# A decoder of twelve sub-layers on eight cores: one load wait shortened, one layer's helper work re-ordered, one layer's additions and loads re-timed

## The chip, the cores and the metric

The kernel runs on the eight cores of one Trainium2 chip, one sequence of 112 rows per core; the cores exchange nothing. The metric is the device time in microseconds (us) of the slowest core. Names used below: PE or TensorE multiplies matrices (PEld loads its weights), DVE or VectorE, ACT or ScalarE and POOL or GpSimd work on rows, and SP or SyncE only issues transfers (DMAs). Every engine runs its own instruction list in order and waits for others by semaphores.

## The reference, cut to what matters

`x` has shape (8, 112, 512). Four layers L0 to L3 each add an attention, a cross-attention and a feed-forward part to `x`, each fed by a layer norm of `x`. What the change touches:

```python
# L0: mLSTM attention, plain cross-attention, and an NF4 feed-forward (weights quantised in blocks of 64)
# L1 attention: differential attention; L1 cross-attention: a decayed summary of the context, the same for all rows
summary = jnp.mean(proj, axis=1, keepdims=True); y = Z + summary
# L1 feed-forward: ternary weights
s = 1.0 / jnp.clip(jnp.mean(jnp.abs(wf)), EPS, None)
return (jnp.clip(jnp.round(wf * s), -1.0, 1.0) / s).astype(w.dtype)
h = jax.nn.silu(bit_linear(x, w_gate)) * bit_linear(x, w_up)
# L2 cross-attention: latent attention, softmax over 375 context rows, 16 heads, then out @ W_o
# L2 feed-forward: eight factor matrices, summed
mixed = jnp.einsum('btd,rde->bte', x, factors) / math.sqrt(rank) + bias
```

## The kernel before

The layers run one after the other; each is one block of five hand-written instruction lists, with a barrier between blocks. Weights live in one SBUF arena whose places are reused, so a load often has to wait until an older tenant is done. Nothing is scheduled by a program: the order is the order in the code.

**L0.** The constants (`ident`, `mhalf`, `ones`, `late`, `eye8`, `early`, `flip`) are fetched by ACT's own DMA queue while SP's queue fetches `x` and the first NF4 weights. Semaphore `loaded` counts the first three constants, `loaded_late` the other four (16 each). DVE scales chunk 0 of the weights, waits for `loaded`, makes the bf16 constants, takes block maxima piece by piece (`block_maxima`; piece 4 is the first that needs the second weight matrix), and forms quantisation steps (`form`). `scale_sums(0)` sums the block scales, TensorE spreads the sum with `ones`, and `dequantized_scales(0)` uses it. TensorE then starts the projections of the L0 attention.

**L1.** Beside the attention, DVE, ACT and TensorE work on the three ternary matrices (gate 0, up 1, down 2, each 128 x 8192 f32): `abs_sums` (ACT, eighths) or `abs_sums_dve`, `total` (TensorE), `means`, `rounds` (DVE, quarters), `bounds` (ACT, quarters), `clips` (DVE, quarters, in the 16-bit type). The context summary of the cross-attention is a generator: each `next(summary)` emits its next step. On TensorE these steps are the weighing of the context rows (24 matmuls), `W_in`, a spread, and the two halves of `W_out`. The output `x` of the attention is followed by the summary's sum and norm (`l1_xattn`), and the feed-forward (`l1_ffn`) needs `q` (the rounded rows) and the clipped gate and up matrices. Its last products use the down matrix in two halves of eight chunks. SP loads `l1f_down` once the values are projected (`proj` 3), and at the end of L1, when matrix 2's last quarter is bounded, `l2x_wo`, the 4 MB output weights of L2's cross-attention.

**L2.** SP first issues the small tensors of the attention (`l2a_bqkv`, cosines, sines, `l2a_bo`) and of the context, then the cross-attention's weights, then four of the eight factor matrices (1 MB each). The other four reuse the buffers of factors 1 to 3, so each waits for an addition. DVE's first work on the projected queries waits for all four small tensors (`small_in` 64). In the cross-attention sixteen heads go in eight stages of two: scores (TensorE), scaling and maxima (DVE), exponentials (ACT), reciprocals and `shares` (DVE), products (TensorE). POOL adds factor r to factor 0, one instruction per factor, from the moment the rotated queries are there. The output product with `l2x_wo` follows the stages, and the feed-forward uses the summed factor.

## Time and profile before

| | us |
|---|---|
| median of 3 runs (583.01 to 583.18) | 583.02 |
| profiled execution, its own time | 580.02 |
| its span on the slowest core (core 5); all cores 568.9 to 578.2 | 578.2 |
| PE busy | 458.2 (79%) |
| DVE busy | 317.7 (55%) |
| ACT busy | 253.3 (44%) |
| POOL busy | 78.8 (14%) |

The span runs from the first to the last instruction of a core; the profiled execution's time is 1.8 us more, and the median 3.0 us above that. Positions below are in us from the span's start. In core 5 L0 ends near 204, L1 near 315, L2 near 470.

### The profile page before, as it was taken

To read this page: it belongs to the slowest core of one execution; us is meant where nothing else is said; L and a number is where in the kernel's file an instruction comes from. 1 tells how busy PE (TensorE), PEld (TensorE's weight loads), DVE (VectorE), ACT (ScalarE), POOL (GpSimd) and SP (SyncE) were. 2 spreads that over 40 slices of the span, in tenths; PEclk is the share of its full clock that TensorE was granted. 3 is DMA by queue.
4 is the path that set the end of the run, shared out by engine and by line. 5 is a ranking of instruction groups with operands and counts; after the bars stand their busy time and mean duration, and the time that the engine had idled before them with its cause. 6 is when DMAs were issued, how large, how long until landed. Compare 5 with 4: busy or idle time off the path is not lost. (4 is left out here: it accounts for less than half of the span.)

```text
span 578.2 us, 7624 instructions; the slowest of 8 cores (568.9 to 578.2 us)
## 1 busy us (share of the span) xinstructions
PE 458.2 (79%) x2895; PEld 277.0 (48%) x2895; DVE 317.7 (55%) x703; ACT 253.3 (44%) x422; POOL 78.8 (14%) x46
## 2 busy tenths in 40 slices
PE   0499999899998976845436966895899969989884
PEld 0054454354447733522223346483577446774752
DVE  2788999989844535587694057236542127240113
ACT  0773593766678613669764013032334001660110
POOL 0211213231100000001040000069500000000000
PEclk9999989999999969558577876797899999999999
DMA  8753000003004069962503999026920099560000
GB/s 243 235 177 117 3 4 1 6 1 149 1 0 177 27 200 342 325 211 92 198 1 129 276 282 330 28 74 207 299 61 1 1 329 341 165 236 1 0 1 16
DMA packets 13125, 76.44 MB, mean 132 GB/s; under 512 B 4545, under 2 KB 5305, under 8 KB 8192
## 3 DMA queue, kind: packets, MB, share of 16 engines
q1 hardware_dynamic: 12254, 75.62, 40.0%
q8 instruction: 23, 0.38, 0.3%
q10 hardware_dynamic: 834, 0.33, 0.3%
q14 instruction: 14, 0.11, 0.1%
HBM read 75.51 MB, written 0.43 MB: 131 GB/s over the span
## 5 line engine op out<-in xcount | busy, mean ns | idle before, releaser
L115 POOL TENSOR_TENSOR row_rstd<-row_rstd,const_mhalf 112x1 f32<-112x1 f32 x12 | 6.6, 549 | 359.3 <-DVE row_rstd L123 359.3
L806 PE MATMUL psum<-weights,l0f_ident 128*128 128x512 bf16 x225 | 52.0, 379 | 0.9 <-DVE weights L639 0.9
L884 ACT ACTIVATE l0f_signs<-weights,l0f_threshold 128x1024 bf16<-128x1024 bf16 (+1 forms) x45 | 45.6, 1098 | 2.0 <-POOL weights L584 2.0
L884 ACT ACTIVATE weights<-weights,l0f_threshold 128x1024 bf16<-128x1024 bf16 x40 | 42.4, 1143 | 4.6 <-POOL weights L584 4.6
L639 DVE TENSOR_SCALAR weights<-weights 128x1024 bf16<-128x1024 bf16 (+1 forms) x115 | 41.6, 426 | 2.7 <-PE psum L806 2.2
L584 POOL TENSOR_TENSOR weights<-weights,l0f_rscale 128x1024 bf16<-128x1024 bf16 (+1 forms) x16 | 29.6, 1847 | 91.0 <-DVE weights L639 61.3
L797 PE MATMUL psum<-l0f_signs,l0f_half_step 128*128 128x512 bf16 x85 | 22.1, 401 | 19.2 <-ACT l0f_signs L884 19.1
L806 PEld LDWEIGHTS psum<-weights,l0f_ident 128*128 128x128 bf16 x225 | 22.0, 98 | 27.7 <-DVE weights L639 1.6
L1967 POOL TENSOR_TENSOR weights<-weights 128x2048 f32<-128x2048 f32 x7 | 31.7, 4526 | 13.0 <-DVE l2a_qk L1940 12.5
L806 PE MATMUL psum<-l0f_steps,l0f_ident 128*128 128x512 bf16 x105 | 26.6, 394 | 3.3 <-DVE l0f_steps L639 3.3
L579 ACT COPY weights<-psum 128x512 bf16<-128x512 bf16 x33 | 25.5, 854 | 7.5 <-PE psum L568 7.5
L2073 ACT ACTIVATE l2a_bqkv<-l2a_bqkv,l2x_mx 112x375 f32<-112x375 f32 x16 | 9.6, 600 | 33.0 <-DVE l2x_mx L1947 33.0
L650 DVE SCALAR_TENSOR_TENSOR weights<-psum,l0f_deq 128x1024 bf16<-128x1024 f32 (+1 forms) x17 | 20.1, 1185 | 6.3 <-PE psum L806 6.3
L153 PE MATMUL psum<-weights,l2a_xnT 128*112 128x512 f32 x40 | 21.2, 688 | 2.1 <-ACT l2a_xnT L1765 0.7
L797 PEld LDWEIGHTS psum<-l0f_signs,l0f_half_step 128*128 128x128 bf16 x85 | 7.9, 100 | 31.0 <-issue 20.0
L1384 ACT ACTIVATE weights<-weights,round_bias 128x2048 bf16<-128x2048 f32 x11 | 22.0, 2001 | 0.8
L2027 PE MATMUL psum<-l2x_shares,l2a_bqkv 112*125 112x112 f32 x96 | 13.8, 298 | 10.0 <-DVE l2x_shares L1950 10.0
L147 PE MATMUL psum<-late,ident 112*112 112x448 bf16 x65 | 15.3, 386 | 6.3 <-PEq L592 2.6
L797 PE MATMUL psum<-weights,l0f_half_step 128*128 128x512 bf16 x80 | 20.3, 405 | 0.0
L639 DVE TENSOR_SCALAR l0f_steps<-weights 128x1024 bf16<-128x1024 bf16 (+1 forms) x55 | 19.8, 419 | 0.1
L660 DVE TENSOR_REDUCE l0f_scale<-weights 128x22 f32<-128x1408 bf16 (+2 forms) x12 | 19.2, 1599 | 0.6 <-PEq L2720 0.6
L2027 PEld LDWEIGHTS psum<-l2x_shares,l2a_bqkv 112*125 112x125 f32 x96 | 12.3, 206 | 14.2 <-DVE l2x_shares L1950 11.4
(485 smaller groups left out, 918.8 us busy)
## 6 DMA issues: line engine op xcount, KB each, us to landing
weights<-in_l2f_factors SPq DMA_DIRECT2D x8, 1024.0 KB, 14.8
weights<-in_l1f_gate SPq DMA_DIRECT2D x2, 2048.0 KB, 14.2
weights<-in_l1f_up SPq DMA_DIRECT2D x1, 4096.0 KB, 28.2
weights<-in_l1f_down SPq DMA_DIRECT2D x1, 4096.0 KB, 26.1
weights<-in_l2x_wo SPq DMA_DIRECT2D x1, 4096.0 KB, 18.6
weights<-in_l3a_wo SPq DMA_DIRECT2D x1, 4096.0 KB, 20.4
weights<-in_l0a_w SPq DMA_DIRECT2D x1, 3104.0 KB, 19.4
weights<-in_l3a_wqu SPq DMA_DIRECT2D x1, 3072.0 KB, 12.6
```

The source lines that it names most:

```text
L153: ins = pe.matmul(out, lhsT[:, c, :], rhs[:, c, :], start=first and c == 0, stop=last and c == chunks - 1)
L579: act.copy(dst, src).then_inc(s["moved"], 1)
L584: eng.tensor_tensor(raw_blocks[:, at, :], raw_blocks[:, at, :], rscale_blocks[:, at].unsqueeze(2).broadcast_to([P, at.stop - at.start, BLO ...
L639: dve.tensor_scalar(step[made % SLOTS][:, 0:width_of(q)].rearrange("p (k e) -> p k e", e=BLOCK), raw_blocks[:, blocks_of(q), :], least[k], ...
L650: dve.scalar_tensor_tensor(raw_blocks[:, at, :], code_sum[q % 2][:, 0:width_of(q)].rearrange("p (k e) -> p k e", e=BLOCK), LOWEST, deq_blo ...
L660: dve.tensor_reduce(scale_blocks[:, first:last], raw_blocks[:, first:last, :], AXX, ALU.max, apply_absolute_value=True).then_inc(s["scales ...
L797: ins = pe.matmul(code_sum[q % 2][:, c:c + 512], half_step[n][:], sign[(q * len(ACT_STEPS) + n) % SIGN_SLOTS][:, c:c + 512], start=n == 0, ...
L806: ins = pe.matmul(code_sum[q % 2][:, c:c + 512], ident16[:], step[made % SLOTS][:, c:c + 512], start=False, stop=last)
L884: act.activation(sign[made % SIGN_SLOTS][:, 0:width_of(q)], raw_blocks[:, blocks_of(q), :].rearrange("p k e -> p (k e)"), ACT.Sign, bias=t ...
L1384: act.activation(self.place(i, n), self.raw[i][:, self.part(n)], ACT.Relu, bias=self.g.round_bias[:, 1:2]).then_inc(self.s["bounded"], 1)
L1967: pool.tensor_tensor(g.factor[0][:], g.factor[0][:], g.factor[r][:], ALU.add).then_inc(g.factor_added, 1)
L2027: ins = pe.matmul(bank[first + n][0:KC, k * S:(k + 1) * S], sc[:, slots(j - 1).start + n, k * KC:(k + 1) * KC], shares[:, slots(j - 1).sta ...
```

## The change

1. L0: DVE waits for `ident` and `mhalf` alone before the constants are made; `ones` is now counted by `loaded_late`, and the wait for that (80, five tensors) stands before `scale_sums(0)`.
2. L1: DVE turns the values and finishes the first half of the softmax before it starts the second half; all four quarters of a `rounds` go together; the `clips` of matrix 0 move behind `q`; two of the eight sums of matrix 2 move from ACT to DVE; the last `rounds`, `bounds` and `clips` of matrix 2 are interleaved. TensorE emits the summary's steps earlier, runs six filler matmuls before `q`, and waits for the down matrix quarter by quarter. `l1f_down` is loaded at `diff` 2.
3. L2: POOL's seven additions become fourteen half additions, five of which wait for `shares` of stages 1, 2, 3, 4 and 8; `l2x_wo` is loaded behind the first four factors of L2 rather than at the end of L1.

```diff
-            dve.wait_ge(g.loaded, 48)
+            dve.wait_ge(g.loaded, 32)
...
             form(1)
+            dve.wait_ge(g.loaded_late, 80)
             scale_sums(0)
...
-            dve.wait_ge(g.loaded_late, 64)
...
-            if half:
+            if not half:
                 dve.wait_ge(s["proj"], 3)
                 dve.transpose(vT.rearrange("p t e -> p e t"),
...
-        for half in range(2):
-            t = tokens(half)
             dve.wait_ge(s["exps"], half + 1)
...
-        tern.rounds(dve, 0, range(0, 3))
+        tern.rounds(dve, 0, range(0, 4))
...
             if half:
                 ins.then_inc(s["proj"], 1)
+                next(summary)
             pe.wait_ge(s["turned"], 2)
...
-        next(summary)
-        next(summary)
...
             if not half:
+                next(summary)
                 tern.total(pe, 0)
...
-        tern.rounds(dve, 1, range(3, 4))
+        tern.abs_sums_dve(dve, 2, range(6, 7))
...
-        tern.clips(dve, 0, range(4))
...
+        tern.abs_sums_dve(dve, 2, range(7, 8))
+        dve.wait_ge(s["rstd"], 1)
         norm_rows(dve, g, 0, xn, s["xn"])
...
+        tern.clips(dve, 0, range(PARTS))
         tern.clips(dve, 1, range(PARTS))
...
-        tern.rounds(dve, 2, range(2, 3))
...
             if n == 0:
-                tern.rounds(dve, 2, range(3, 4))
+                tern.clips(dve, 2, range(0, 2))
+                tern.rounds(dve, 2, range(2, 3))
+        tern.rounds(dve, 2, range(3, 4))
...
+        pe.wait_ge(s["xn"], 1)
+        keep_clock(pe, g, bank[6], 6)
...
-        tern.abs_sums(act, 2, range(0, 6))
+        act.wait_ge(g.l1_sems["attn_y"], 1)
+        tern.abs_sums(act, 2, range(0, 2))
         act.wait_ge(s["q_turned"], 1)
...
-        tern.abs_sums(act, 2, range(6, 8))
+        tern.abs_sums(act, 2, range(2, 6))
...
-                sp.wait_ge(attn_sems["proj"], 3)
+                sp.wait_ge(attn_sems["diff"], 2)
                 load(sp, g, d, "l1f_down")
...
-                sp.wait_ge(tern_sems["bounded"], 12)
-                load(sp, g, d, "l2x_wo")
...
-                sp.wait_ge(g.factor_added, r - 3)
+                sp.wait_ge(g.factor_added, 2 * (r - 3))
...
+        stage = {(3, 0): 1, (3, 1): 2, (4, 0): 3, (4, 1): 4, (5, 0): STAGES}
         for r in range(1, 8):
             pool.wait_ge(g.factor_in[r], 16)
-            pool.tensor_tensor(g.factor[0][:], g.factor[0][:], g.factor[r][:], ALU.add).then_inc(g.factor_added, 1)
-            pool.wait_ge(g.factor_added, r)
+            for half in range(2):
+                if (r, half) in stage:
+                    pool.wait_ge(s["shares"], stage[(r, half)])
+                total, term = (g.factor[n][:, 2 * half:2 * half + 2, :] for n in (0, r))
+                pool.tensor_tensor(total, total, term, ALU.add).then_inc(g.factor_added, 1)
+            pool.wait_ge(g.factor_added, 2 * r)
...
                 xattn_factors(sp, range(0, 4))
+                load(sp, g, d, "l2x_wo")
                 sp.wait_ge(attn_sems["x_done"], 1)
...
-                for name in ("ident", "mhalf", "ones"):
+                for name in ("ident", "mhalf"):
                     act.dma_start(held[name][:], d[f"c_{name}"]).then_inc(g.loaded, 16)
-                for name in ("late", "eye8", "early", "flip"):
+                for name in ("ones", "late", "eye8", "early", "flip"):
                     act.dma_start(held[name][:], d[f"c_{name}"]).then_inc(g.loaded_late, 16)
```

**TensorE, L1 attention.** From the values' projection to the second total; L1084 and L1095 (L1082 and L1091 after) are the scores and the heads, 56 small matmuls a half; L1213, L1221 and L1222 (L1210, L1218, L1219 after) are the summary's first two steps; L1359 (L1355 after) is a `total`. Before:

```order
L1076 MATMUL psum<-weights,l1a_xnT 128x512 x2
L1084 MATMUL psum<-l1a_prod 32x32 x56
L1213 MATMUL psum<-l1s_wcol,ctx_rows 128x1 x12
L1221 MATMUL psum<-weights,l1s_memT 32x512 x4
L1222 MATMUL psum<-weights,l1s_wsum 32x512
L1095 MATMUL psum<-l1a_pool_prod,l1a_prod 32x16 x56
L1359 MATMUL psum<-l1t_asum,const_ones 128x8
L1095 MATMUL psum<-l1a_pool_prod,l1a_prod 32x16 x56
```

The same place after the change:

```order
L1073 MATMUL psum<-weights,l1a_xnT 128x512 x2
L1210 MATMUL psum<-l1s_wcol,ctx_rows 128x1 x12
L1082 MATMUL psum<-l1a_prod 32x32 x56
L1091 MATMUL psum<-l1a_pool_prod,l1a_prod 32x16 x56
L1218 MATMUL psum<-weights,l1s_memT 32x512 x4
L1219 MATMUL psum<-weights,l1s_wsum 32x512
L1355 MATMUL psum<-l1t_asum,const_ones 128x8
L1091 MATMUL psum<-l1a_pool_prod,l1a_prod 32x16 x56
```

The weighing of the context now stands ahead of the second half's scores, and `W_in` behind the first half's heads.

**VectorE, from the cross-attention's `x` to the clipped up matrix.** L1285 writes `x`, L1390 is a clip, L1433 writes `q` (L1282, L1386 and L1429 after). Before:

```order
L1285 SCALAR_TENSOR_TENSOR x_rows<-l1a_prod,l1x_st,x_rows 112x512
L134 BN_STATS row_six<-x_rows 112x6
L1390 TENSOR_SCALAR weights<-l1t_aside 128x2048
L1390 TENSOR_SCALAR weights<-weights 128x2048 x3
L121 BN_AGGR row_mv<-row_six 112x2
L123 TENSOR_SCALAR row_rstd<-row_mv 112x1
L129 TENSOR_SCALAR l1a_prod<-x_rows,row_mv,row_rstd 112x512
...
L1433 TENSOR_SCALAR l1a_prod<-l1a_prod 112x512
L1390 TENSOR_SCALAR weights<-weights 128x2048 x4
```

After the change:

```order
L1282 SCALAR_TENSOR_TENSOR x_rows<-l1a_prod,l1x_st,x_rows 112x512
L134 BN_STATS row_six<-x_rows 112x6
L1433 BN_AGGR row_mv<-row_six 112x2
L1434 TENSOR_SCALAR row_rstd<-row_mv 112x1
L1345 TENSOR_REDUCE l1t_asum<-weights 128x1
L129 TENSOR_SCALAR l1a_prod<-x_rows,row_mv,row_rstd 112x512
...
L1429 TENSOR_SCALAR l1a_prod<-l1a_prod 112x512
L1386 TENSOR_SCALAR weights<-l1t_aside 128x2048
L1386 TENSOR_SCALAR weights<-weights 128x2048 x7
```

The four clips of matrix 0 left the path to `q`, and one sum of matrix 2 (L1345) stands in the norm.

**SyncE, the border of L1 and L2.** Each row is a transfer. Before:

```order
L98 DMA weights<-in_l2a_wqk 128x4096
L98 DMA weights<-in_l2x_wo 128x8192
L2655 ISA x51
L1572 UNCONDITIONAL_BRANCH
L2141 UNCONDITIONAL_BRANCH
L1666 DMA l2a_bqkv<-in_l2a_bqkv 112x1536
L1667 DMA l2a_cos<-in_c_l2a_cos 112x32
L1668 DMA l2a_sin<-in_c_l2a_sin 112x32
L1669 DMA l2a_bo<-in_l2a_bo 112x512
```

After the change `in_l2x_wo` stands here, behind the factors:

```order
L98 DMA weights<-in_l2x_wqr 96x2048
L1922 DMA weights<-in_l2f_factors 128x2048 x4
L98 DMA weights<-in_l2x_wo 128x8192
L2106 DMA l2a_bo<-in_l2f_bias 112x512
L1922 DMA weights<-in_l2f_factors 128x2048 x4
```

## Rows read from the trace of the kernel before

**Rows 1.** Spans and mean granted TensorE clock, two of the cores.

```profile
core 4: 574.5 us, clock 0.891
core 5: 578.2 us, clock 0.895
```

**Rows 2.** Timeline, VectorE, core 5, start of L0: start, us, operation, [idle before, releaser].

```profile
16.75 0.23 DVE L702 CAST l0f_ident<-const_ident 128x128 bf16<-128x128 f32 x1 [8.45 <-DMA const_ones<-in_c_ones]
...
39.07 0.16 DVE L674 TENSOR_SCALAR l0f_mean<-psum 128x1 bf16<-128x1 f32 x1 [1.81 <-PE psum L815]
```

**Rows 3.** Timeline, VectorE, core 4, start of L0.

```profile
26.72 1.62 DVE L660 TENSOR_REDUCE l0f_scale<-weights 128x22 f32<-128x1408 bf16 x1 [1.23 <-DMA weights<-in_l0f_w]
...
31.87 0.28 DVE L667 TENSOR_REDUCE l0f_gsum<-l0f_grp 88x1 f32<-88x128 f32 x1
```

**Rows 4.** Timeline, TensorE, core 4, first projection of L0.

```profile
35.36 5.46 PE L153 MATMUL psum<-l0a_xnT,weights 128*8 128x112 f32 x48
```

**Rows 5.** Timeline, VectorE, core 5, first instruction of L1.

```profile
204.96 0.11 DVE L988 MEMSET l1a_xnT<- 128x64 f32 x1 [1.16 <-PEq L592]
```

**Rows 6.** Timeline, VectorE, core 4, first instruction of L1.

```profile
200.49 0.11 DVE L988 MEMSET l1a_xnT<- 128x64 f32 x1 [1.18 <-PEq L592]
```

**Rows 7.** Timeline, TensorE, core 5, L1 attention to the first projections of L2.

```profile
230.88 0.26 PE L1084 MATMUL psum<-l1a_prod 16*32 16x32 f32 x7 [4.28 <-issue]
231.07 5.20 PE L1213 MATMUL psum<-l1s_wcol,ctx_rows 125*128 125x1 f32 x24
...
251.08 0.39 PE L1095 MATMUL psum<-l1a_pool_prod,l1a_prod 32*32 32x16 f32 x12 [4.39 <-issue]
...
306.47 3.51 PE L1526 MATMUL psum<-weights,l1a_pool_prod 128*112 128x512 bf16 x8 [0.52 <-DVE weights L1390]
311.67 1.93 PE L1526 MATMUL psum<-weights,l1a_pool_prod 128*112 128x512 bf16 x8 [1.69 <-DVE weights L1390]
...
319.81 12.28 PE L153 MATMUL psum<-weights,l2a_xnT 128*112 128x512 f32 x24 [0.71 <-ACT l2a_xnT L1765]
```

**Rows 8.** Timeline, ScalarE, core 5, L1: the bounds and the first sum of matrix 2.

```profile
261.54 14.57 ACT L1384 ACTIVATE weights<-weights,round_bias 128x2048 bf16<-128x2048 f32 x7
276.02 1.04 ACT L1341 ACTIVATE l1a_wo<-weights 128x1024 f32<-128x1024 f32 x1
```

**Rows 9.** Timeline, VectorE, core 5, L1: clips of matrix 0, mean of matrix 2.

```profile
275.85 1.89 DVE L1390 TENSOR_SCALAR weights<-weights 128x2048 bf16<-128x2048 bf16 x3
...
287.75 0.17 DVE L1364 TENSOR_REDUCE l1t_mean<-psum 128x1 f32<-128x8 f32 x1 [3.51 <-PE psum L1359]
```

**Rows 10.** Transfers issued at 310 to 345, core 5: KB, us from issue to landing.

```profile
weights<-in_l2x_wo SPq DMA_DIRECT2D x1, 4096.0 KB, 18.6
...
l2a_bo<-in_l2a_bo SPq DMA_DIRECT2D x1, 224.0 KB, 15.7
```

**Rows 11.** Timeline, VectorE, core 5, L2 attention.

```profile
332.52 0.69 DVE L1681 TENSOR_TENSOR l2a_qk<-psum,l2a_bqkv 112x512 f32<-112x512 f32 x1 [15.50 <-DMA l2a_bo<-in_l2a_bo]
...
347.35 0.61 DVE L1692 TENSOR_REDUCE l2a_mx<-psum 112x4 f32<-112x448 f32 x1
```

**Rows 12.** Timeline, VectorE, core 4, L2 attention.

```profile
326.77 0.69 DVE L1681 TENSOR_TENSOR l2a_qk<-psum,l2a_bqkv 112x512 f32<-112x512 f32 x1 [11.21 <-DMA l2a_bo<-in_l2a_bo]
...
340.58 0.61 DVE L1692 TENSOR_REDUCE l2a_mx<-psum 112x4 f32<-112x448 f32 x1
```

**Rows 13.** Timeline, GpSimd, core 5, the factor additions.

```profile
381.32 32.15 POOL L1967 TENSOR_TENSOR weights<-weights 128x2048 f32<-128x2048 f32 x7 [12.50 <-DVE l2a_qk L1940]
```

**Rows 14.** Timeline, VectorE, core 5, L2 cross-attention: shares of stages 1, 7, 8, and the output.

```profile
395.14 4.72 DVE L1950 TENSOR_TENSOR l2x_shares<-const_ident,l2x_sums 112x224 f32<-112x224 f32 x1
...
433.81 0.39 DVE L1950 TENSOR_TENSOR l2x_shares<-const_ident,l2x_sums 112x224 f32<-112x224 f32 x1
...
438.72 0.39 DVE L1950 TENSOR_TENSOR l2x_shares<-const_ident,l2x_sums 112x224 f32<-112x224 f32 x1
...
460.75 0.69 DVE L1954 TENSOR_TENSOR x_rows<-x_rows,psum 112x512 f32<-112x512 f32 x1 [21.64 <-PE psum L2050]
```

More of the change, by code:

```diff
@@ L1017, in vector @@
                               ALU.subtract).then_inc(s["shifted"], 1)
-        for half in range(2):
-            t = tokens(half)
+            if not half:
+                dve.wait_ge(s["proj"], 3)
+                dve.transpose(vT.rearrange("p t e -> p e t"),
+                              bank[3][:, :].rearrange("p (h e) -> p e h", h=H).unsqueeze(2).broadcast_to([P, VD, 2, H])).then_inc(s["turned"], 1)
             dve.wait_ge(s["exps"], half + 1)
@@ L1043, in vector @@
         dve.tensor_tensor(square, rows, rows, ALU.mult).then_inc(s["square"], 1)
-        tern.rounds(dve, 0, range(3, 4))
         tern.abs_sums_dve(dve, 1, range(6, 8))
+        dve.wait_ge(s["wo_in"], 32)
+        x = g.x[:, 0, :]
+        link(dve.tensor_tensor(x, x, bo[:], ALU.add))
         dve.wait_ge(s["scales"], 2)
@@ L1048, in vector @@
         tern.means(dve, 1)
-        tern.rounds(dve, 1, range(0, 3))
+        tern.rounds(dve, 1, range(0, 4))
         dve.wait_ge(s["y"], 1)
@@ L1124, in scalar @@
             act.activation(e[:, tokens(half), :], e[:, tokens(half), :], ACT.Exp, scale=SCALE).then_inc(s["exps"], 1)
-        tern.abs_sums(act, 0, range(4, 6))
+            if not half:
+                tern.abs_sums(act, 0, range(4, 8))
+                next(summary)
         next(summary)
-        tern.abs_sums(act, 0, range(6, 7))
-        next(summary)
-        tern.abs_sums(act, 0, range(7, 8))
-        tern.abs_sums(act, 1, range(0, 6))
+        tern.abs_sums(act, 1, range(0, 5))
         act.wait_ge(s["heads"], 1)
@@ L1136, in scalar @@
         next(summary)
+        tern.abs_sums(act, 1, range(5, 6))
         act.wait_ge(s["square_sum"], 1)
@@ L1352, in total @@
     def total(self, pe, i):
-        pe.wait_ge(self.s["abs_sums"], (8, 14, 22)[i])
+        pe.wait_ge(self.s["abs_sums"], (8, 14, 20)[i])
         if i:
-            pe.wait_ge(self.s["abs_sums2"], 2)
+            pe.wait_ge(self.s["abs_sums2"], (0, 2, 4)[i])
             pe.wait_ge(self.s["means"], i)
@@ L1436, in vector @@
         link = Link(dve, s["dve_link"])
-        norm_scales(dve, link, g, s["var"], s["rstd"])
+        link(dve.bn_aggr(g.mv[:, 0, :], g.six[:, 0, :]))
+        dve.tensor_scalar(g.rstd[:, :, 0], g.mv[:, :, 1], LN_EPS, None, ALU.add).then_inc(s["var"], 1)
+        tern.abs_sums_dve(dve, 2, range(7, 8))
+        dve.wait_ge(s["rstd"], 1)
         norm_rows(dve, g, 0, xn, s["xn"])
@@ L1474, in vector @@
             if n == 0:
-                tern.rounds(dve, 2, range(3, 4))
+                tern.clips(dve, 2, range(0, 2))
+                tern.rounds(dve, 2, range(2, 3))
+        tern.rounds(dve, 2, range(3, 4))
         link(dve.tensor_scalar(hm[:, 4:5], hm[:, 0:1], mean[0:S, 2:3], 1.0 / 127, ALU.mult, ALU.mult))
-        tern.clips(dve, 2, range(PARTS))
+        tern.clips(dve, 2, range(2, PARTS))
         dve.wait_ge(s["y"], 1)
@@ L1521, in tensor @@
             chunks = range(n * IC // 2, (n + 1) * IC // 2)
[L1523 removed]
             pe.wait_ge(s["hT"], k + 1)
             for c in chunks:
+                if c % PARTS == 0:
+                    pe.wait_ge(tern_sems["tern"], 2 * PARTS + c // PARTS + 1)
                 ins = pe.matmul(bank[2][0:S, :], hT[:, c, :], tern_down[:, c, :], start=k == 0 and c == chunks.start,
@@ L1556, in scalar @@
                      bank[n][:].bitcast(BF16)[:, 0:8 * S].rearrange("p (c t) -> p c t", c=8)).then_inc(s["hT"], 1)
-        tern.bounds(act, 2, range(2, PARTS))
+            tern.bounds(act, 2, range(2 + n, 3 + n))
     return sync, vector, gpsimd, tensor, scalar, s
@@ L2120, in tensor @@
         turn_rows(pe, g, xn, bank[0], s["xn_turned"])
-        pe.wait_ge(g.factor_added, RANK - 1)
+        pe.wait_ge(g.factor_added, 2 * (RANK - 1))
         pe.wait_ge(s["xnT"], 1)
```

7 lines of the change are left out of this document (removed).

## The prediction

> **What bounds the kernel now.** I read the spans first [rows 1]: core 5 ends last at 578.2, core 4 at 574.5, with nearly the same granted clock. So the 3.7 us between them must be found as positions in the timelines, and an edit has to help both kinds of core to count in full. Two places part them. The first is the start. On core 5 VectorE sits idle for 8.45 us until the constant `ones` lands, and reaches the block-scale mean at 39.07 [rows 2]. On core 4 the wait for the constants is short; VectorE stands instead at the fourth block maximum until 26.72 for the second weight matrix, and its first projection starts at 35.36 [rows 3, 4]. The difference persists: L1 starts at 204.96 on core 5 and at 200.49 on core 4 [rows 5, 6], and 4.5 us is what parted them at the mean. Cores 1, 2 and 7 behave as core 5, cores 0, 3 and 6 as core 4. The second place is the start of L2: VectorE waits 15.50 us on core 5 and 11.21 us on core 4 for `l2a_bo`, a 224 KB tensor queued behind the 4 MB of `l2x_wo` [rows 10 to 12]. In L1 TensorE's order sets the attention [rows 7], ScalarE's bounds and the sum behind them the feed-forward's start [rows 8, 9]. In the L2 cross-attention I read the eight `shares`: an early one takes 4.72 us, the last two 0.39, and the early ones lie beside GpSimd's additions, 32.15 us for seven, 4.59 each [rows 13, 14].
>
> The sum is made against the profiled execution: its span is 578.2, its time 580.02. The median is 583.02. I subtract the change in the slowest core's span from the median.
>
> **L0, the wait for `ones`.** On core 5 the whole 8.45 us goes, but what comes next is the second weight matrix, which core 4 shows to land at 26.7 [rows 3]. After the change I expect every core to reach that point then. From there core 4's own rows give the rest: `form(1)` ends at 31.87 + 0.28 = 32.1 [rows 3], the sum, the TensorE spread and the mean follow at about 34.0. TensorE then starts at about 33.3 or a little later behind the mean in its order, in place of 35.36 on core 4 [rows 4], where the DVE steps between `ones` and the maxima were in the way: 2.1 earlier. On core 5, whose mean at 39.07 [rows 2] puts its projection at about 39.9, it is 6.7 earlier. Both land L1 at about 198.3 (200.49 − 2.1, 204.96 − 6.7 [rows 5, 6]). Bounds: core 4 gains 0 to 3, core 5 the 4.5 that levels it with core 4 up to the full 8.45. `loaded_late` now has `ones` too; those five tensors are small, issued at the same moment as before, and have until 32 to land; I cost this wait at nothing, and if they land later than that, each us costs one.
>
> **L1, −6.4.** The chain through the attention is TensorE's: scores, VectorE's softmax, heads. Before, the weighing stands between the second scores and the heads and takes 5.20 us for 24 records, with `W_in` behind it 1.94 [rows 7]. After, the weighing is ahead of the second scores and `W_in` behind the first heads. VectorE works in the first half's softmax while the weighing runs, so it is mostly covered. Bounds: nothing, if all of it only moves, or worse by 4.28 if a pause now falls into a wait; better by 5.20 if all is covered. I take half of the weighing, 2.6, and 1.0 for the `W_in` that is off the first heads: −3.6. The two idle stretches marked "issue", 4.28 and 4.39 us [rows 7], I leave where the instruction count puts them.
>
> The norm and `q`: the clips of matrix 0 leave, three of them 1.89 us together [rows 9], and one sum of VectorE enters, for which the nearest row is ScalarE's 1.04 [rows 8]. But ScalarE binds there: seven bounds in 14.57 us, then the first sum, 1.04 [rows 8], and the third mean waits 3.51 for TensorE behind them [rows 9]. With two of eight sums on VectorE, ScalarE saves 2 x 1.04 = 2.1; it loses about 1.6, my choice between 0 and the 3.51 of that wait, because it now turns `q` before four of the remaining sums. Net −0.5; bounds −2.5 to +1.
>
> The tail: the second eight down products wait 1.69 for a clip, and both groups take 3.51 and 1.93 [rows 7]: the first at the lower of the two clock levels (1.2 GHz), judged by the second's 1.93. With the last rounds and clips interleaved the sixteen run from about 305.8 and end near 311.3 instead of 313.6: −2.3; bounds 0 to −3.5. Sum of L1: −3.6 − 0.5 − 2.3 = −6.4. All ends together would be −11 to +5; three separate terms do not all fall to one side, so I use −9 to +3.
>
> **L2, start: −7.9 on core 5, −2.6 on core 4.** With `l2x_wo` away from ahead of it, `l2a_bo` no longer has 18.6 us of another's transfer before it [rows 10], and is there before TensorE has a product. Then the wait is TensorE's: it starts the projections at 319.81 and takes 12.28 for 24 matmuls [rows 7], a third of them for the queries, 4.1 evenly, up to 5.5 as the first ones run at the lower clock. VectorE would start at about 325.3, not 332.52 (core 5): 7.2 earlier, an idle of 15.50 − 7.2 = 8.3. On core 4 the idle goes from 11.21 to the same 8.3: 2.9 earlier. What is late next is the third projection. From L1681 to L1692 it now takes 347.35 − 332.52 = 14.83 on core 5 and 340.58 − 326.77 = 13.81 on core 4 [rows 11, 12]; I take 14.1 on both, hence −0.7 and +0.3. Bounds: the second and third projection could bind fully, which costs another 3.
>
> **L2, cross-attention: −9.2.** From the first to the last `shares` it is 438.72 − 395.14 = 43.58 us; the last stage takes 438.72 − 433.81 = 4.91, and seven such are 34.4 [rows 14]. GpSimd's additions end at 381.32 + 32.15 = 413.5 [rows 13], inside the first stages, so the 9.2 us are theirs. After, four halves (2.3 each) end at 390.5, ahead of the first shares; one half each follows shares 1 to 4, started just after the blocked instruction and done 2.3 us later, within a stage of 4.9; the last six (13.8 us) follow stage 8, where the output product and its wait cover 21.64 us [rows 14] and the feed-forward's norm is still to come. Bounds: 0 if the halves block other VectorE steps of the stages, −9.2 if none. I take −9.2, because outside `shares` the stage's VectorE steps are short and spaced. Here the trace shows 4.72 against 0.39 beside an addition of 4.59: the whole operation seems to be waited out. The Trainium skill, "SBUF — State Buffer", section "SBUF: two separate sides", says that the port pair which VectorE and GpSimd share is locked for one whole instruction and that the loser is blocked. The trace agrees with it (4.72 beside 4.59); by that rule a half addition can still cost what rival 2 below prices, and its sum would be nothing gained here, against 9.2 by the row of 0.39.
>
> **Sum.** Core 5: 578.2 − 6.7 − 6.4 − 7.9 − 9.2 = 548.0. Core 4: 574.5 − 2.1 − 6.4 − 2.6 − 9.2 = 554.2. The slowest core becomes one of core 4's kind, near 554.2, which is 24.0 less than 578.2. 583.0 − 24.0 = **559.0 us**.
>
> **The rivals.**
> 1. L1 gives nothing or loses 3. The weighing is 5.20 us ahead of the second scores, and VectorE may be done with the first softmax before them; with a 4.28 pause there too, the second half starts late [rows 7]. For it: in that stretch VectorE mostly waits for TensorE. Against: the same work goes from behind the scores, where it was waited for too. It gives 565.4 to 568.4; chance 0.12. The pauses stay in every case of my sum. The Trainium skill, "Advanced Engine Details and Errata", section "ISA Cache", puts a line of instruction memory at 256 instructions; if the pauses are such lines, they move with the code and none vanishes by reordering.
> 2. The halves still meet VectorE. Each of the four halves inside the stages takes 2.3 us; if each holds up a two-input step of VectorE in full, that is 4 x 2.3 = 9.2, all that was to be gained. For it: 4.72 beside an addition of 4.59 [rows 13, 14]. Against: a half starts right after `shares`, and a stage is 4.91 long, so it is over before the next `shares`. It gives 559.0 + 9.2 = 568.2; chance 0.08.
> 3. L0 levels the cores but does not help core 4's kind (the second matrix lands later, because the constants still compete with it, or another step fills the gap): 559.0 + 2.1 = 561.1. Chance 0.13.
> 4. More than forecast: L1 at its bound of −9 and the start of core 4's kind at −3: 559.0 − 2.6 − 0.9 = 555.5, and 552 if its second and third projection also come 3 earlier. Chance 0.08.
> 5. Slower than before: `l2x_wo`, 4 MB, now behind four factors, is not there when the output product wants it. That product starts no earlier than 460.75 − 21.64 = 439.1 now [rows 14], 415 with 24 us gained; the transfer must land after 439 for the kernel to be no faster. The transfers are issued near 310 to 345, and the 4 MB took 18.6 us [rows 10]; it would take seven like it in a row, (439 − 310) / 18.6, where some two stand ahead. Chance 0.02. The last six half additions have the same form: at 4.59 each instead of 2.3 they would be 27.5 us, 6 past the cover of 21.64 [rows 14], which is not enough to cross.
> 6. The change does not do what it says (the waits come back one by one elsewhere), no change of time: 0.02.
>
> **How the numbers follow.** The forecast, 0.55, has a range of its own of 555 to 565: the L1 term from −9 to −3, and the 3 us of the L2 start. The range for all cases reaches to 552 and to 568, which leaves out the upper ends of cases 1 and 2 and cases 5 and 6, some 0.12. Changes under 0.2% (1.2 us) can hardly be told from none. All cases but 5 and 6 are faster: 0.96; same 0.02; slower 0.02.
>
> **What would show it.** L0: L702 starts near 8.3, the fourth L660 waits for the weight transfer until about 26.7, the mean has no wait, and L988 starts near 198.3 on every core. L1: the pause stays "issue", about 4 us; `q` is little earlier, the first down product starts 1 to 2 us earlier relative to it, with no wait for a clip between its groups. L2: L1681 released by TensorE after about 8.3 us idle, not by a transfer; all L1950 at 0.39; fourteen additions of about 2.3; no wait of TensorE for `l2x_wo`, nor of the feed-forward for the last addition. It would be wrong if core 4's kind keeps its start, if the half additions still meet VectorE's two-input steps, or if the scores of L1's second half come later than before.

## The result and the profile after

The kernel is faster: the ratio to the kernel before is 0.9519, with a 95% interval of 0.947 to 0.9568, so 25 to 31 us of 583, around 28. The four runs were 551.58, 557.14, 565.19 and 577.04, median 561.16; the two longer ones had cores of one die at a clearly lower TensorE clock and are left out of the ratio, as such runs are in every ratio below. The profiled execution took 557.14. 559.0 with 552.0 to 568.0 was forecast, that is 4.1% less; 4.8% was measured.

The slowest core of the profiled execution is not of the kind that was forecast to be slowest. Spans and mean clock of four of its cores:

```profile
core 0: 555.3 us, clock 0.883
...
core 2: 543.2 us, clock 0.906
...
core 4: 547.5 us, clock 0.907
core 5: 546.5 us, clock 0.900
```

Cores 4 and 5 stood at 574.5 and 578.2 [rows 1] and were forecast at 554.2 and 548.0. Core 0 is last only through the end of the program, L3. TensorE alone, in two stretches of L3, core 0 and then core 2 (columns: stretch, length, busy time with count, granted clock, DMA share, GB/s):

```profile
510.00:520.00 10.00, 10.00 (x65) 0.72 0.00 0
530.00:540.00 10.00, 9.29 (x41) 0.81 0.00 0
```

```profile
510.00:520.00 10.00, 9.23 (x47) 1.00 0.00 0
530.00:540.00 10.00, 6.61 (x23) 1.00 0.00 0
```

From the output of L2's cross-attention to the end, cores 0 and 1 take 127.7 and 127.5 us, the other six 118.9 to 120.5. In the run of 551.58 core 0 spans 544.9. So I read the change in the means over the cores, stretch by stretch, each from one execution:

| mean of 8 cores, us | before | after | L0 alone | L1 alone* | load alone | POOL alone | L1 + load |
|---|---|---|---|---|---|---|---|
| start to L1 | 203.5 | 199.4 | 199.9 | 204.7 | 204.6 | 203.5 | 204.4 |
| L1, to its output `x` | 107.9 | 102.4 | 107.6 | 102.3 | 107.9 | 107.9 | 100.6 |
| to L2's first maxima | 29.3 | 22.0 | 29.9 | 33.1 | 24.0 | 29.5 | 22.0 |
| to the first shares | 47.8 | 48.4 | 48.3 | 48.2 | 47.4 | 48.3 | 48.3 |
| first to last shares | 43.5 | 33.0 | 42.4 | 43.5 | 43.5 | 33.0 | 43.5 |
| to the output's addition | 22.0 | 22.0 | 22.0 | 22.0 | 22.0 | 22.0 | 22.0 |
| to the end | 120.4 | 121.4 | 119.5 | 120.0 | 120.7 | 118.2 | 119.5 |

(* mean of cores 4 to 7: cores 0 and 1 ran at a mean clock of 0.87 and 0.86 in that execution. Before, these four cores have 108.1 and 30.6 in the second and third row.) The after column less the before column, taken before rounding: −4.1 − 5.5 − 7.4 + 0.7 − 10.5 + 1.0 = −25.8; the mean span fell from 574.4 to 548.6.

**Start of L0.** VectorE of core 5, the rows that answer to [rows 2, 3]:

```profile
7.99 0.22 DVE L702 CAST l0f_ident<-const_ident 128x128 bf16<-128x128 f32 x1
...
25.48 1.62 DVE L660 TENSOR_REDUCE l0f_scale<-weights 128x22 f32<-128x1408 bf16 x1 [1.13 <-DMA weights<-in_l0f_w]
...
33.61 0.16 DVE L674 TENSOR_SCALAR l0f_mean<-psum 128x1 bf16<-128x1 f32 x1 [0.85 <-PE psum L815]
```

The 8.45 us of waiting for `ones` are gone, the second weight matrix is what VectorE waits for, and the mean moved from 39.07 to 33.61. TensorE of core 4 around the first projection:

```profile
27.90 2.32 PE L797 MATMUL psum<-weights,l0f_half_step 128*128 128x512 bf16 x10
30.06 2.75 PE L806 MATMUL psum<-weights,l0f_ident 128*128 128x512 bf16 x11
32.65 1.03 PE L806 MATMUL psum<-l0f_steps,l0f_ident 128*128 128x512 bf16 x4
33.51 0.28 PE L815 MATMUL psum<-l0f_gsum,const_ones 88*128 88x1 f32 x2
33.66 1.02 PE L806 MATMUL psum<-l0f_steps,l0f_ident 128*128 128x512 bf16 x4
34.61 5.46 PE L153 MATMUL psum<-l0a_xnT,weights 128*8 128x112 f32 x48
```

It starts at 34.61, only 0.75 earlier than in [rows 4], with no idle time ahead of it: TensorE works through dequantising matmuls given earlier. L1 starts at 200.09 on core 4 and 199.86 on core 5, where it was 200.49 and 204.96 [rows 5, 6]: the cores are level, as forecast, but 1.8 and 1.6 us later than forecast.

**L1.** TensorE of core 5, for [rows 7]:

```profile
226.16 0.59 PE L1082 MATMUL psum<-l1a_prod 16*32 16x32 f32 x28 [1.87 <-issue]
...
234.65 0.41 PE L1091 MATMUL psum<-l1a_pool_prod,l1a_prod 32*32 32x16 f32 x16 [6.58 <-issue]
...
241.76 0.40 PE L1091 MATMUL psum<-l1a_pool_prod,l1a_prod 32*32 32x16 f32 x12 [0.97 <-issue]
242.09 2.05 PE L1225 MATMUL psum<-const_ones,l1a_prod 128*128 128x112 f32 x8
...
297.87 5.21 PE L1530 MATMUL psum<-weights,l1a_pool_prod 128*112 128x512 bf16 x16
...
308.09 10.52 PE L153 MATMUL psum<-weights,l2a_xnT 128*112 128x512 f32 x24 [0.71 <-ACT l2a_xnT L1767]
```

The three idle stretches marked "issue" are 9.4 us together, 11.2 before; on the mean of the cores 9.0 and 9.3. From the start of L1 to the end of the heads (the start of L1225, L1228 before) the mean fell from 44.1 to 41.5 us. But VectorE hands the heads on only when it has ended a group of `rounds`. VectorE of core 5, before and after:

```profile
245.89 3.68 DVE L1375 TENSOR_SCALAR weights<-weights,l1t_rmean 128x2048 f32<-128x2048 f32 x3
251.53 2.81 DVE L983 COPY l1a_oT<-psum 32x112 f32<-32x112 f32 x8 [1.96 <-PE psum L1095]
```

```profile
239.91 4.87 DVE L1371 TENSOR_SCALAR weights<-weights,l1t_rmean 128x2048 f32<-128x2048 f32 x4
244.70 2.79 DVE L983 COPY l1a_oT<-psum 32x112 f32<-32x112 f32 x8
```

Before, VectorE waits for the heads and copies them 0.12 us behind their end. After, all four quarters of `rounds` stand ahead of the copy, and it starts 2.61 us behind their end (2.5 on the mean). In TensorE's rows the sixteen down products run without a gap, and the projections of L2 take 10.52 where they took 12.28. VectorE of core 5, third mean and output, for [rows 9]:

```profile
279.64 0.17 DVE L1360 TENSOR_REDUCE l1t_mean<-psum 128x1 f32<-128x8 f32 x1 [1.82 <-PE psum L1355]
...
303.12 0.75 DVE L1481 SCALAR_TENSOR_TENSOR x_rows<-psum,l1f_hm,x_rows 112x512 f32<-112x512 f32 x1 [1.47 <-PE psum L1530]
```

**L2.** VectorE of core 5, the end of the wait in [rows 11], and the output for [rows 14]:

```profile
312.48 0.69 DVE L1683 TENSOR_TENSOR l2a_qk<-psum,l2a_bqkv 112x512 f32<-112x512 f32 x1 [5.97 <-DMA l2a_bo<-in_l2a_bo]
...
325.10 0.62 DVE L1694 TENSOR_REDUCE l2a_mx<-psum 112x4 f32<-112x448 f32 x1
...
427.41 0.69 DVE L1956 TENSOR_TENSOR x_rows<-x_rows,psum 112x512 f32<-112x512 f32 x1 [21.64 <-PE psum L2057]
```

The wait fell from 15.50 to 5.97 us. A DMA still ends it here, 0.6 us late; on five of the eight cores TensorE ends it, after 5.35 or 5.36. GpSimd and VectorE of core 4 in the stages, for [rows 13, 14]:

```profile
358.58 9.42 POOL L1974 TENSOR_TENSOR weights<-weights 128x1024 f32<-128x1024 f32 x4 [13.95 <-DVE l2a_qk L1942]
...
407.07 14.12 POOL L1974 TENSOR_TENSOR weights<-weights 128x1024 f32<-128x1024 f32 x6 [17.39 <-DVE l2x_shares L1952]
```

```profile
372.65 0.39 DVE L1952 TENSOR_TENSOR l2x_shares<-const_ident,l2x_sums 112x224 f32<-112x224 f32 x1
376.48 0.39 DVE L1952 TENSOR_TENSOR l2x_shares<-const_ident,l2x_sums 112x224 f32<-112x224 f32 x1
...
406.51 0.39 DVE L1952 TENSOR_TENSOR l2x_shares<-const_ident,l2x_sums 112x224 f32<-112x224 f32 x1
```

All shares take 0.39, and the first two are 3.83 apart, less than the 4.91 that I had taken for every stage. The output comes 22.0 us behind the last shares, as before, so `l2x_wo` is not late.

### The profile page after: what moved, and what is told of

It reads as the page before. It is cut to its first block and busy times, and to the rows that moved or that the text cites. A ratio compares the mean times of both kernels' runs of the same rounds, so it can differ in the third digit from the quotient of the medians.

```text
span 555.3 us, 7640 instructions; the slowest of 8 cores (543.2 to 555.3 us)
## 1 busy us (share of the span) xinstructions
PE 462.2 (83%) x2901; PEld 279.1 (50%) x2901; DVE 311.1 (56%) x705; ACT 250.8 (45%) x418; POOL 77.6 (14%) x53
## 3 DMA queue, kind: packets, MB, share of 16 engines
q1 hardware_dynamic: 12254, 75.62, 42.3%
## 5 line engine op out<-in xcount | busy, mean ns | idle before, releaser
L639 DVE TENSOR_SCALAR weights<-weights 128x1024 bf16<-128x1024 bf16 (+1 forms) x115 | 41.5, 425 | 2.7 <-PE psum L806 2.2
L584 POOL TENSOR_TENSOR weights<-weights,l0f_rscale 128x1024 bf16<-128x1024 bf16 (+1 forms) x16 | 29.5, 1847 | 91.7 <-DVE weights L639 59.7
L1974 POOL TENSOR_TENSOR weights<-weights 128x1024 f32<-128x1024 f32 x14 | 32.7, 2353 | 40.8 <-DVE l2x_shares L1952 28.0
L797 PE MATMUL psum<-l0f_signs,l0f_half_step 128*128 128x512 bf16 x85 | 23.8, 425 | 10.6 <-ACT l0f_signs L884 10.6
L147 PE MATMUL psum<-late,ident 112*112 112x448 bf16 x71 | 17.8, 403 | 14.5 <-DVE l1a_prod L129 8.1
L147 PEld LDWEIGHTS psum<-late,ident 112*112 112x112 bf16 x71 | 10.0, 147 | 23.2 <-issue 11.1
L153 PE MATMUL psum<-weights,l2a_xnT 128*112 128x512 f32 x40 | 19.4, 638 | 2.1 <-ACT l2a_xnT L1767 0.7
L797 PEld LDWEIGHTS psum<-l0f_signs,l0f_half_step 128*128 128x128 bf16 x85 | 8.4, 105 | 23.7 <-issue 13.6
L806 PEld LDWEIGHTS psum<-l0f_steps,l0f_ident 128*128 128x128 bf16 x105 | 10.7, 103 | 19.0 <-DVE l0f_steps L639 6.4
L797 PE MATMUL psum<-weights,l0f_half_step 128*128 128x512 bf16 x80 | 18.6, 379 | 0.0
```

Of the source, the lines that this page charges most:

```text
L147: pe.matmul(bank[0:S, 0:4 * S], g.ident16[0:S, 0:S], g.late16[:], start=True, stop=True)
L153: ins = pe.matmul(out, lhsT[:, c, :], rhs[:, c, :], start=first and c == 0, stop=last and c == chunks - 1)
L584: eng.tensor_tensor(raw_blocks[:, at, :], raw_blocks[:, at, :], rscale_blocks[:, at].unsqueeze(2).broadcast_to([P, at.stop - at.start, BLO ...
L639: dve.tensor_scalar(step[made % SLOTS][:, 0:width_of(q)].rearrange("p (k e) -> p k e", e=BLOCK), raw_blocks[:, blocks_of(q), :], least[k], ...
L797: ins = pe.matmul(code_sum[q % 2][:, c:c + 512], half_step[n][:], sign[(q * len(ACT_STEPS) + n) % SIGN_SLOTS][:, c:c + 512], start=n == 0, ...
L806: ins = pe.matmul(code_sum[q % 2][:, c:c + 512], ident16[:], step[made % SLOTS][:, c:c + 512], start=False, stop=last)
```

## The experiments

### Each part alone

The edits are the diff's hunks for L0; for L1 with its load of `l1f_down`; for the place of `l2x_wo`; and for GpSimd with the counts that wait for it.

> The kernel before with the L0 edit alone (the constants ones counted with the late ones). Theory from the two traces: cores whose block-scale mean came at 39 to 41 us gain about 5.5 us at the start of L1, cores that had it at 34.6 to 35.3 gain 0.5 to 1.5, because TensorE's own queue of dequantising matmuls, back to back ahead of the first projection, then sets it. Spans of all cores lie between 568 and 574, the slowest at 573 to 574, so the time falls by 4 to 5 us (583 to about 578.5). Rival: the late cores' wait returns at the start of L2 (l2a_bo behind l2x_wo lands when it lands), and the time falls by less than 2.

> The kernel before with L1's edits alone. From the traces L1 shrinks by 5.5 us on the mean of the cores (107.9 to 102.4 from its first VectorE instruction to the output x), 0.8 of it in the attention. Theory: the 4 MB transfer of l2x_wo at the end of L1 and l2a_bo behind it start earlier too, so the gain stays: 583 to about 577. Rival: the small tensors of L2 land no earlier (the DMA queue is full since l1f_down), and the L2 wait of 11 to 15 us grows by what L1 saved: 583 to about 582.

> The kernel before with l2x_wo's load moved behind the first four factors, nothing else. Theory: the wait for l2a_bo falls to 6 to 8 us on all cores, the span from the output x of L1 to L2's first VectorE work falls from 16.2 to about 9 us on the mean, and the slowest core gains 7 to 9: 583 to about 575. Rival: TensorE or the later weights (l2x_wuq and on, now earlier themselves) bind next and only 3 to 4 us are left of it.

> The kernel before with the paced half additions alone. Theory: the eight shares go from 43.5 us first to last to 32.5 to 34, nothing else moves: 583 to about 572.5. Rival: with the factors landing later than in the changed kernel (they stand behind l2x_wo), the first four halves reach into the first stages, and 2 to 4 us of it are lost: about 576.

| | ratio to before | interval |
|---|---|---|
| L0 alone | 0.9874 | 0.9808 to 0.994 |
| L1 alone | 0.9933 | 0.9891 to 0.9974 |
| load of `l2x_wo` alone | 0.9865 | 0.9814 to 0.9916 |
| GpSimd alone | 0.981 | 0.976 to 0.986 |

**L0** gave about what was expected (1.3%; 0.8% was expected): all cores start L1 at 199.2 to 200.7, and what they won there stays; the start of L2 has 29.9 us against 29.3. The rival, that the wait comes back in L2, falls. Of the mean span's 4.7 us, 3.6 are at the start; another 1.1 are in the shares, where on cores 0 and 1 fewer additions fell beside them (37.6 and 40.3 us first to last).

**L1 alone** gave less than expected, and the table says where it went. On cores 4 to 7 L1 is 5.8 us shorter, and the stretch behind it 2.5 us longer (over all eight cores 5.9 and 3.8). VectorE of core 5 in that kernel, the first work on the queries:

```profile
328.57 0.69 DVE L1685 TENSOR_TENSOR l2a_qk<-psum,l2a_bqkv 112x512 f32<-112x512 f32 x1 [16.74 <-DMA l2a_bo<-in_l2a_bo]
```

16.74 in place of 15.50, and 15.2 in place of 13.6 on the mean of cores 4 to 7: part of what L1 won is waited away behind the queued 4 MB. Its rival holds in part, for about two fifths of the gain on these cores.

**The load alone** brings the stretch to 24.0 us, and on six of the eight cores TensorE now ends the wait. VectorE of cores 0 and 2 in that kernel:

```profile
321.95 0.69 DVE L1679 TENSOR_TENSOR l2a_qk<-psum,l2a_bqkv 112x512 f32<-112x512 f32 x1 [8.31 <-PE psum L153]
```

```profile
319.63 0.69 DVE L1679 TENSOR_TENSOR l2a_qk<-psum,l2a_bqkv 112x512 f32<-112x512 f32 x1 [5.35 <-PE psum L153]
```

8.31 is the 8.3 of the prediction, and five of the cores have it. On core 2 the granted clock is 1.00 from 310 on, and it is 5.35; on core 0 it is 0.51 in 315 to 320.

**GpSimd alone** gave the largest part, the shares at 33.0 us with the factors behind `l2x_wo` as before; its rival (2 to 4 us lost) falls.

### L1 and the load together

> The kernel before with L1's edits and the later load of l2x_wo together, without the other two. Alone they gave 0.7% and 1.4%; with L1 alone, 5.6 us were won in L1 and 3.8 us of it lost again before L2's first maxima (16.2 + 13.1 before, 18.7 + 14.4 us with L1 alone). Theory (the small tensors land when the queue is through, so L1's gain needs the freed queue): together the stretch from L1's output x to L2's first maxima is 22 us on an undisturbed die, 2 less than with the load alone since TensorE enters L2 at the higher clock, and the sum is 5.5 + 7.4 = 13 us or 2.2%, more than 0.7% + 1.4%. Rival (the two simply add): 24 us for that stretch and 2.0%.

The ratio is 0.9703 (0.9638 to 0.9768). The two alone multiply to 0.980; the intervals touch, so the times alone do not settle it, but the stretches do: L1 and the start of L2 together are 14.6 us shorter, against 5.3 for the load alone and 3.3 for L1 alone on its four cores. Of these 6.0 us more, at least 4.5 are in the start of L2: 22.0 in the last column, as in the whole change, where the load alone has 24.0 and L1 alone lost 2.5. The rest is in L1, where the stretches marked "issue" were 7.8 us in this execution and 9.1 in that of L1 alone. The theory holds for the start of L2.

### Additions: size or place

```diff
-        stage = {(3, 0): 1, (3, 1): 2, (4, 0): 3, (4, 1): 4, (5, 0): STAGES}
+        stage = {}
```

> The changed kernel with its fourteen half additions back to back, none waiting for shares. Theory (where they lie decides): all halves run from the rotated queries on for 33 us, the shares of the first three stages block again, now for up to 2.3 us each instead of 4.6, and the eight shares take 38 to 43 us first to last instead of 32.5 to 33.9: 5 to 9 us slower than the changed kernel, ratio to before about 0.963 to 0.968. Rival (the size decides): halves are too short to hold VectorE up and the eight shares stay below 35: ratio near 0.952.

For whole additions the inner loop over halves goes, `stage` is `{3: 1, 4: 3, 5: STAGES}`, and each addition counts 2.

> The changed kernel with seven whole additions: two ahead, the third after shares 1, the fourth after shares 3, the last three after shares 8. Theory (pacing decides): an addition of 4.6 us started right behind shares fits a stage of 4.9, so the eight shares stay at 33 to 35 us and the time is within 1 us of the changed kernel. Rival (halving is needed, since other two-input steps of VectorE inside a stage are held up by a whole addition): 2 x 2.3 to 2 x 4.6 us more, 37 to 43 us for the eight shares.

Unpaced: ratio 0.9648 (0.9595 to 0.9702), as the theory had it, but its slower cores are those with a lower clock. Its cores 4 and 5, whose clock is as in the changed kernel, have 33.6 and 33.9 us first to last shares and spans of 546.9 and 546.8. GpSimd, then VectorE, of core 4 in that kernel:

```profile
360.13 33.27 POOL L1974 TENSOR_TENSOR weights<-weights 128x1024 f32<-128x1024 f32 x14 [12.50 <-DVE l2a_qk L1942]
```

```profile
373.95 0.57 DVE L1952 TENSOR_TENSOR l2x_shares<-const_ident,l2x_sums 112x224 f32<-112x224 f32 x1
377.97 1.34 DVE L1952 TENSOR_TENSOR l2x_shares<-const_ident,l2x_sums 112x224 f32<-112x224 f32 x1
382.75 1.35 DVE L1952 TENSOR_TENSOR l2x_shares<-const_ident,l2x_sums 112x224 f32<-112x224 f32 x1
387.92 0.95 DVE L1952 TENSOR_TENSOR l2x_shares<-const_ident,l2x_sums 112x224 f32<-112x224 f32 x1
```

With halves in every one of the first four stages the shares still take up to 1.35 instead of 0.39, but the stages hardly get longer: 1.1 us are lost in all. My theory, 38 to 43 us, fell there. On cores 0 to 3, where TensorE's granted clock was 0.84 in 362 to 378, the first three shares take 2.3 to 2.6, 1.33 and 1.7 to 1.9 us, and first to last is 37.6 to 37.9, close to the theory; paced whole additions have 33.9 on cores 0 to 5, at 0.84 in the same stretch. So pacing halves is worth 1 us, or some 4 on the cores with the lower clock.

Whole and paced: ratio 0.9601 (0.9536 to 0.9666), first to last 33.6 to 33.9. GpSimd, then VectorE, of core 6:

```profile
371.14 4.52 POOL L1972 TENSOR_TENSOR weights<-weights 128x2048 f32<-128x2048 f32 x1 [5.15 <-DVE l2x_shares L1952]
```

```profile
374.41 1.50 DVE L1952 TENSOR_TENSOR l2x_shares<-const_ident,l2x_sums 112x224 f32<-112x224 f32 x1
379.35 0.39 DVE L1952 TENSOR_TENSOR l2x_shares<-const_ident,l2x_sums 112x224 f32<-112x224 f32 x1
```

An addition from 371.14 to 375.66 holds the second shares up to 375.9; that is all. So pacing alone gives 9.6 to 9.9 of the 10.5 us, at either clock, and halving alone as much at the full clock but only 5.6 to 5.9 on the cores at 0.84; what cost 10 us before is whole additions and no pacing together.

### All late additions behind the stages

`stage` is `{(3, 0): STAGES}` in the changed kernel.

> The changed kernel with the ten half additions from factor 3 on all behind the shares of stage 8. Ten take 23.5 us, and the loads of factors 6 and 7 wait for some of them. Theory (the last additions are hidden by the output product and the norm, with some 10 us to spare behind the six halves): the stage pitch is 3.8 to 4.9 with no addition beside it, as now, and the feed-forward of L2 waits for at most 5 us: 0 to 5 us slower. Rival (loads of factors 6 and 7 behind the additions come late): over 8 us slower.

Two runs, 549.43 and 556.52; 0 to 5 us slower was expected, and it is not slower. GpSimd of core 5:

```profile
404.64 23.59 POOL L1974 TENSOR_TENSOR weights<-weights 128x1024 f32<-128x1024 f32 x10 [37.46 <-DVE l2x_shares L1952]
```

The additions end at 428.2 and TensorE's product with the sum starts at 430.80: ten halves are hidden as well, with 2.6 us to spare, and all eight cores have 32.5 us first to last (33.0 on the mean in the changed kernel, whose cores 3, 4 and 7 have 33.9, as cores 1, 3 and 4 have with GpSimd alone). The spans are 543.1 to 547.6. So none of the late halves needs a place inside the stages. That this variant beats the change is not shown by two runs.

### The attention of L1

The weighing is put behind the second scores again, with ScalarE's copy of it:

```diff
-                next(summary)
             pe.wait_ge(s["turned"], 2)
...
             ins.then_inc(s["scores"], 1)
+        next(summary)
```

> The changed kernel with the weighing of the context behind the second scores again (TensorE and ScalarE's copy with it), as before. Theory (instruction fetches set the attention, the order is worth little): the attention of L1 stays at 58 to 61 us from L1's first instruction to its x, since the four idle stretches marked issue keep their sum of 8 to 11 us: less than 1.5 us from the changed kernel. Rival (the order is what counts, 3.6 us as predicted): the attention is 62 to 63 us and the kernel 3 us slower.

> The changed kernel with l1f_down issued when the values are projected, as before, not after the softmax. Theory (the fetch of instructions shares the DMA engines with the weights): the idle stretch of TensorE in the heads, 5.1 to 7.7 us now, changes by at least 1 us one way or the other because 4 MB more stand in front of or beside it; the attention moves with it. Rival: the place of l1f_down is nothing for the attention, the stretch stays at 5 to 8 us.

The probe for idle DMA engines is the changed kernel with

```diff
-                load(sp, g, d, "l1f_up")
                 clear(sp, g.to_clear)
...
-                sp.wait_ge(attn_sems["diff"], 2)
+                sp.wait_ge(attn_sems["heads"], 1)
+                load(sp, g, d, "l1f_up")
                 load(sp, g, d, "l1f_down")
```

> The changed kernel with l1f_up and l1f_down issued only when the heads are done, as a probe: it will be slower in all, since the up sums come later. Theory (TensorE's stretches marked issue in L1's attention are fetches of its instructions, slow because 12 MB of weights are on the same DMA engines): with the engines idle each is below 1.5 us, their sum falls from 8 to 11 us to under 4, and the heads are 5 us earlier. Rival (a fixed cost of such small matmuls or of the fetch itself): the sum stays at 8 to 11.

| mean of 8 cores, us | before | after | weighing behind | down early | quiet |
|---|---|---|---|---|---|
| L1's start to the end of the heads | 44.1 | 41.5 | 41.2 | 41.4 | 34.0 |
| L1's start to its attention's `x` | 59.7 | 58.9 | 58.9 | 58.3 | 69.4 |
| "issue" stretches in scores and heads | 9.3 | 9.0 | 6.3 | 9.3 | 1.6 |

**Weighing behind** has no ratio (561.25 to 574.37), but the attention is read from the trace: 58.9, as in the changed kernel. The place of the weighing is worth nothing there. The stretches were expected at 8 to 11 and are 6.3; the 2.7 us less are taken by the weighing, which lies open again and takes 5.3 us in place of 2.8. **Down early** has no ratio either (556.25 the lowest); the stretches keep their sum, its rival holds. **Quiet** shows what lengthens the stretches. TensorE of core 5 in that kernel:

```profile
224.22 0.45 PE L1082 MATMUL psum<-l1a_prod 16*32 16x32 f32 x31 [0.80 <-issue]
...
228.46 0.41 PE L1091 MATMUL psum<-l1a_pool_prod,l1a_prod 32*32 32x16 f32 x16 [2.11 <-issue]
...
234.66 2.05 PE L1225 MATMUL psum<-const_ones,l1a_prod 128*128 128x112 f32 x8
```

All engines of core 5 in 225 to 235, first in the changed kernel, then in this one (after stretch and length: busy time of PE, PEld, DVE, ACT and POOL, granted clock, DMA share, GB/s):

```profile
225.00:235.00 10.00, 2.25 (x145) 2.11 (x146) 4.58 (x9) 1.38 (x4) 0.00 (x0) 0.50 0.87 228
```

```profile
225.00:235.00 10.00, 7.89 (x237) 4.36 (x237) 6.08 (x14) 1.70 (x5) 0.00 (x0) 0.50 0.01 3
```

The same stretch of heads that waited 6.58 waits 2.11, and L1225, behind the heads, starts at 234.66 and not at 242.09, 7.4 us earlier. On the mean the heads end 7.5 us earlier. (The kernel is slower in all, 568.4, since the sums of the up matrix come late.) So the loads lengthen the stretches. That the stretches are fetches of TensorE's instructions is inferred from the queues: the page of the changed kernel has `q8 instruction` with 23 packets and 0.38 MB in the whole kernel, some 16 KB each, beside 75.62 MB of weights and tensors, and on core 5 three of these packets fall in 222 to 243, where the three stretches are. The Trainium skill, "Advanced Engine Details and Errata", section "ISA Cache", names 16 KB lines of 256 instructions. The trace agrees: by that figure the 2901 matmuls and 2901 weight loads that the profile counts are 22.7 lines, an estimate, and the queue has 23 packets. Here such a stretch is 0.5 to 2.1 us with the DMA engines nearly idle and up to 7.7 us in the changed kernel.

### The filler matmuls

The changed kernel without `keep_clock(pe, g, bank[6], 6)` and the wait ahead of it.

> The changed kernel without the six filler matmuls ahead of q. Theory (the fillers keep TensorE at 2.4 GHz through the gate and down products and into L2): without them the granted clock in L1's feed-forward is half for longer, L1's feed-forward from q to the output is 1 to 2 us longer than 30.4, and L2's first product comes 8.3 us behind the norm, as with the load moved alone, instead of 5.4: 3 to 5 us slower. Rival (the down products without a gap between them do it alone): under 1 us slower.

Four runs of 556.75 to 558.73, and 23.5 us from the third mean to the output on the mean of the cores, as with the fillers. TensorE of core 5 in that kernel:

```profile
298.05 5.42 PE L1528 MATMUL psum<-weights,l1a_pool_prod 128*112 128x512 bf16 x16
```

5.42 against 5.21, and the next layer's projections take 10.52 in both, as on five other cores (cores 0 and 1 have 12.85, where the granted clock ahead of them was 0.81). My theory fell: the fillers are worth nothing that these runs show. The down products in one piece, or L1's other edits, bring the clock up: these projections take 10.52 on all eight cores of L1 alone and on only one of eight before.

## Why the prediction was right where it was, and where not

The time, the sign and the four places were right: 559.0 forecast with 552 to 568, 557.14 and 551.58 in the two runs of the ratio. Some terms were too large, some too small, and on the mean over the cores they cancelled. That 557.14 is so near is in part luck: its slowest core owes its place to a clock in L3 that the prediction did not have in it.

- **L0, core 4's kind: −2.1 forecast, −0.4 measured.** The step that failed is "TensorE then starts at about 33.3". I took the projection's start from VectorE's mean, while TensorE was busy without a gap with matmuls given before; that whole run of matmuls moved by 0.75, and the projection behind it by as much. Core 5 gained 5.1, not 6.7, for the same reason. `ones` was there in time, as forecast.
- **L1's attention: −3.6 forecast, −0.8 measured on the mean.** The step that failed is "The chain through the attention is TensorE's: scores, VectorE's softmax, heads." It stops at the heads, and the `rounds` that the change puts ahead of VectorE's copy of them were put at nothing. Up to the end of the heads 2.6 us were won (44.1 to 41.5), with the pauses at nearly the same sum (9.3 and 9.0), as I had taken them. Behind it 1.8 were lost again (15.6 to 17.3): on the mean the copy starts 2.3 to 2.7 us behind the heads in every kernel with L1's edits except the quiet one (3.9), and 0.12 in every kernel without them. No run has the fourth quarter of `rounds` back behind the copy, so what that would give is not shown. The sign that I had named, later scores of the second half, did come: they are ready 0.9 us later on the mean. Still the heads end earlier, so rival 1 (L1 gives nothing or loses 3) did not come. And what is won up to the heads is not won by the place of the weighing, as that run shows.
- **L1, norm and means: −0.5 forecast, −1.3 measured** (8.0 + 7.7 + 5.7 to 7.3 + 5.8 + 6.9), **the tail −2.3 forecast, −3.4 measured** (−2.4 on core 5, whose rows I had priced; cores 0 to 4 had both groups of down products and the clip's wait in 8.5 to 8.9 us before, core 5 in 7.1, and all have 4.9 to 5.4 after). The wait for the third mean fell from 3.51 to 1.82 on core 5. With the attention it makes −5.5 for −6.4.
- **Start of L2: −7.9 and −2.6 forecast, −11.7 on core 5 and −6.4 on core 4 measured.** The mechanism was right. The mis-sized term is the 8.3 us idle: it is 8.31 where TensorE comes in at the lower level and 5.35 where it comes at 2.4 GHz, and with L1's edits it does. The 14.1 us from there to the maxima were too long as well: 12.6 on core 5, 13.2 on core 4. I took L1 and L2 as independent; together they gave 14.6 us, apart 8.6.
- **Shares: −9.2 forecast, −10.5 measured.** I priced the seven stages at the last one's 4.91; the first is 3.83. Rival 2 did not come: in the changed kernel all shares take 0.39. Unpaced halves held shares up by 0.1 to 2.2 us, that is for what was left of a half of 2.35, and the whole addition above held one up to 0.25 us behind its own end. The Trainium skill, "SBUF — State Buffer", section "SBUF: two separate sides", states that when a VectorE operation with two SBUF inputs meets a GpSimd one that reads SBUF, whichever starts first has the shared ports for its whole instruction. The trace agrees with it.
- **The slowest core.** 554.2 was forecast for core 4's kind, and it is 547.5: its L1 became 10.7 us shorter, since before it had the longest attention of all, 62.9 us. The profiled slowest is 555.3 by a lower clock in L3 on cores 0 and 1, of which the prediction said nothing. The slowest of the other six stands at 549.3, so without that clock the time would be near the 551.58 of the other run, below the forecast's own 555 to 565.
- Rival 5, late output weights or additions: the output comes 22.0 us behind the last shares as before, and even with ten halves behind stage 8 the sum is there 2.6 us early.

What stays open: which of L1's edits shortens the path to the heads and which brings TensorE's clock up ahead of L2, what the fourth quarter of `rounds` costs by itself, and what sets the clock in L3 of cores 0 and 1.

## What to carry to other kernels

Read a start of work from the queue of the engine that does it, not from the input that it waits for: if that engine runs without a gap, an earlier input gives nothing. When a chain goes from one engine to the next, look at what stands ahead of the hand-over in the next engine's order. A small transfer behind a large one can cancel part of what is won ahead of it, so measure such edits together. A stretch of idle time marked "issue" in a run of many tiny matmuls, beside a heavy stream of weights, may be a fetch of instructions: here re-ordering moved it, and a quieter moment shortened it.
